# A decoder layer on one core: attention of one batch beside the quantised layer of the batch before it, and a four-slot ring that splits the expert weights

### What is the reference?

```python
x = x + attention(layernorm(x))        # 16 heads of 32, causal, with a linear position bias, softmax
x = x + quantised(layernorm(x), fside, ctx)  # per batch: int8 linear 512->512, silu(gate) * up, int8 linear 256->512
x = x + moe(layernorm(x))              # 32 experts, 8 a token; expert: (silu(x @ w1) * (x @ v1)) @ w2, width 192

def int8_linear(x, w):
    s = sqrt(max(amax(|x|, 0), EPS) / max(amax(|w|, 0), EPS))
    xs, ws = x / s, w * s
    x_scale, w_scale = amax(|xs|, -1) / 127, amax(|ws|, -1) / 127
    return clip(round(xs / x_scale)) @ clip(round(ws / w_scale)).T * x_scale * w_scale.T
```

### What does the change do?

The dense part becomes five stages. A stage holds the attention of batch n and the quantised layer and expert choice of batch n-1, interleaved by hand in each engine's queue; the first has only the former, the last only the latter. Banks 0 to 5 of PSUM belong to the attention, 6 and 7 to the quantised layer. The expert weights come in one packed array and are split in chunks of 128x640 through four slots, 32 chunks a batch (8 experts): ScalarE rounds the high half, GpSimd subtracts for the low one, SyncE loads and stores. ScalarE issues the 16 moves of the high halves of q and k itself, SyncE the 8 of the low ones. An exponential covers one bank (five for a pair of heads, where there were two of 1280 columns). In the expert part no expert is split late, and the lists of the first eight tiles are read one by one.

```diff
-EB = 7
-LATE = E - B * EB
+EB = 8
+SOON = 8
+UNITS = 5
...
+WU = KD * 2 * F
+WE = WU + 2 * D
+SLOTS, CHUNK = 4, WE // 4
+CHUNKS = EB * WE // CHUNK
...
+        p32 = sb("p32", [P, 4, PCOLS], F32)
+        staged = p32[:, :, :].rearrange("p a c -> p (a c)").bitcast(F16)
+        qk_hi, qk_lo = (staged[:, n * 8 * S:(n + 1) * 8 * S].rearrange("p (n s) -> p n s", n=8) for n in range(2))
...
+            def load_chunk(n, j):
+
+                c = j % 4 * CHUNK
+                sp.dma_start(w32[:, j % SLOTS, :], w_up_down[n * EB + j // 4][:, c:c + CHUNK]).then_inc(c_ld[j % SLOTS].sem, 16)
+
+            def chunks(n, js, last):
+
+                for j in js:
+                    sp.wait_ge(c_lo.sem, c_lo.at(n, j + 1))
+                    if j + SLOTS < CHUNKS or not last:
+                        load_chunk(n, j + SLOTS)
+                    c = j % 4 * CHUNK
+                    sp.dma_start(split_w[n * EB + j // 4].rearrange("p (s c) -> p s c", s=2)[:, :, c:c + CHUNK], w16[:, j % SLOTS, :, :]).then_inc(c_st[j % SLOTS].sem, 16)
+
+            def attention_operands(n, which):
+
+                dst, lo_row = ((qop, 64), (kop, 32))[which]
+                sp.wait_ge(qk_lo_ok.sem, qk_lo_ok.at(n, 4 * which + 4))
+                for i in range(HG):
+                    sp.dma_start(dst[lo_row:lo_row + HD, i::HG, :], qk_lo[HD * i:HD * i + HD, 4 * which:4 * which + 4, :]).then_inc(op_ld.sem, 16)
...
+            def chunks_lo(n, js):
+
+                for j in js:
+                    pool.wait_ge(c_hi.sem, c_hi.at(n, j + 1))
+                    nc.gpsimd.tensor_tensor(w16[:, j % SLOTS, 1, :], w32[:, j % SLOTS, :], w16[:, j % SLOTS, 0, :], ALU.subtract).then_inc(c_lo.sem, 1)
...
+            def attention_operands(n, which):
+
+                dst, hi_rows = ((qop, (0, 32)), (kop, (0, 64)))[which]
+                act_e.wait_ge(qk_hi_ok.sem, qk_hi_ok.at(n, 4 * which + 4))
+                for r in hi_rows:
+                    for i in range(HG):
+                        act_e.dma_start(dst[r:r + HD, i::HG, :], qk_hi[HD * i:HD * i + HD, 4 * which:4 * which + 4, :]).then_inc(op_ld.sem, 16)
+
+            def chunks_hi(n, js):
+
+                for j in js:
+                    q, lap = j % SLOTS, j // SLOTS
+                    act_e.wait_ge(c_ld[q].sem, c_ld[q].at(n, lap + 1))
+                    act_e.wait_ge(c_st[q].sem, c_st[q].at(n, lap))
+                    nc.scalar.copy(w16[:, q, 0, :], w32[:, q, :]).then_inc(c_hi.sem, 1)
...
+            def exponentials(n, p, units):
+
+                for u in units:
+                    m = UNITS * p + u
+                    act_e.wait_ge(st_mm.sem, st_mm.at(n, m + 1))
+                    if p > 1:
+                        act_e.wait_ge(pv_mm.sem, pv_mm.at(n, p - 1))
+                    h0 = 2 * p % 4
+                    if u < 4:
+                        dst = p32[:, h0 + u // 2, 512 * (u % 2):512 * (u % 2) + 512]
+                        src = bank[m % 4]
+                    else:
+                        dst = p32[:, h0:h0 + 2, 1024:PCOLS]
+                        src = bank[m % 4].rearrange("p (a c) -> p a c", a=2)
+                    nc.scalar.activation(dst, src, ACT.Exp, scale=float(SCALE)).then_inc(e_ok.sem, 1)
...
+            def stage(b, back, more):
+
+                n = b + 1
+                if more:
+                    columns_hi(n)
+                    chunks_hi(n, (0, 1))
+                    projected(n, (0, 1))
+                    chunks_hi(n, (2, 3))
+                    projected(n, (2,))
+                if back:
+                    shifted(b, 0, 1)
+                if more:
+                    projected(n, (3,))
+                if back:
+                    shifted(b, 0, 0)
+                if more:
+                    attention_operands(n, 0)
+                    chunks_hi(n, (4,))
+                if back:
+                    rounded(b, 0, 1)
+                if more:
+                    projected(n, (4,))
+                if back:
+                    rounded(b, 0, 0)
+                    turned(b, 0, 1)
+                if more:
+                    projected(n, (5,))
+                    chunks_hi(n, (5, 6))
+                if back:
+                    turned(b, 0, 0)
+                    for t in range(NT):
...
+                if more:
+                    chunks_hi(n, range(11, 15))
+                    maxima_rows(n, 0)
+                    chunks_hi(n, range(15, 18))
+                    exponentials(n, 0, range(4))
+                    maxima_rows(n, 1)
+                    exponentials(n, 0, (4,))
+                    chunks_hi(n, (18,))
+                    exponentials(n, 1, range(UNITS))
+                    outputs(n, 0)
+                    chunks_hi(n, (19,))
+                    exponentials(n, 2, range(UNITS))
+                    outputs(n, 1)
+                    chunks_hi(n, (20,))
+                if back:
+                    act_e.wait_ge(x2_ok.sem, x2_ok.at(b, 4))
+                    act_e.dma_start(o_dram[b], x1[:, :, :]).then_inc(out_st.sem, 16)
+                if more:
+                    exponentials(n, 3, range(UNITS))
+                    outputs(n, 2)
+                    chunks_hi(n, (21,))
...
+                if more:
+                    chunks_hi(n, (26, 27))
+                    for g in range(HG):
+                        act_e.wait_ge(norm_ok.sem, norm_ok.at(n, g + 1))
+                        nc.scalar.copy(t_hi[:, g, :], oT[:, g, :]).then_inc(oT_hi_ok.sem, 1)
+                    chunks_hi(n, range(28, 32))
...
+            stage(-1, False, True)
...
             with act_e.Fori(0, B - 1) as b:
-                batch(b, True)
-            batch(B - 1, False)
+                stage(b, True, True)
+            stage(B - 1, True, False)
...
+            def stage(b, back, more, ahead):
+
+                n = b + 1
+                if back:
+                    dve.wait_ge(x1_ok.sem, x1_ok.at(b, 4))
+                    moments(b, 0)
+                if more:
+                    columns_lo(n)
+                if back:
+                    column_maxima(b, range(6))
+                    dve.wait_ge(x3_lo.sem, x3_lo.at(b, 0))
+                    normed(b, 0)
+                if more:
+                    projected(n, (0, 1))
+                if back:
+                    column_maxima(b, range(6, 10))
+                    smoothing(b, 0)
...
+                if more:
+                    row_maxima(n, range(4))
+                if back:
+                    weight_steps_out(b, 1)
+                if more:
+                    row_maxima(n, range(4, 8))
+                if back:
+                    for t in range(NT):
+                        linear_out(b, 1, t)
+                    for t in range(NT):
+                        dve.wait_ge(l_ok.sem, l_ok.at(b, 4 + t + 1))
+                        nc.vector.tensor_tensor(x1[:, t, :], o32[:, t, :], x1[:, t, :], ALU.add).then_inc(x2_ok.sem, 1)
+                    dve.wait_ge(x2_ok.sem, x2_ok.at(b, 4))
+                    moments(b, 1)
+                if ahead:
+                    moments_a(n + 1)
+                if back:
+                    normed(b, 1)
+                if ahead:
+                    normed_a(n + 1)
+                if back:
+                    final_lo(b, range(KD))
+                    route(b)
+                if more:
+                    inverse(n)
+                if back:
+                    route_gates(b)
+                if more:
+                    attention_out(n)
+                if back:
+                    route_rest(b)
+                if more:
+                    residual(n)
...
+            def stage(b, back, more):
+
+                n = b + 1
+                if more:
+                    columns(n, back)
+                if back:
+                    pe.wait_ge(r_read.sem, r_read.at(b, 0))
+                    column_maxima(b, range(6))
+                if more:
+                    projected(n, (0, 1))
+                if back:
+                    column_maxima(b, range(6, 10))
+                if more:
+                    projected(n, (2, 3))
+                if back:
+                    broadcasts(b, 0)
+                if more:
+                    projected(n, (4,))
+                if back:
+                    turned(b, 0, 1)
...
+                if more:
+                    pe.wait_ge(v_ok.sem, v_ok.at(n, 4))
+                    pe.wait_ge(op_ld.sem, op_ld.at(n, 24))
+                    score_maxima(n, range(4))
+                    maxima_rows(n, 0)
+                    score_maxima(n, range(4, 8))
+                if back:
+                    linear(b, 1, (0, 1))
+                if more:
+                    pe.wait_ge(s_max.sem, s_max.at(n, 24))
+                    pe.wait_ge(m_ld.sem, m_ld.at(n, 1))
+                    scores(n, 0, range(4))
+                    maxima_rows(n, 1)
+                    scores(n, 0, (4,))
+                    scores(n, 1, range(UNITS))
```

(187 more changed lines are left out.)

1253 lines of the change are left out of this document (628 added, 625 removed).

### Where does the old version spend its time?

How to read it: one execution, slowest core, us unless ns; L and a number is a source line. 1 busy time by engine, 2 the same in 40 slices (tenths; PEclk the granted TensorE clock), 3 DMA queues, 4 the chain that set the end, 5 groups by cost and what they waited for, 6 DMA issues and landing times. The chain is left out here.

```text
span 1646.6 us, 29604 instructions
## 1 busy us (share of the span) xinstructions
PE 1193.6 (72%) x8392; PEld 673.7 (41%) x8393; DVE 855.4 (52%) x2452; ACT 550.5 (33%) x1042; POOL 911.4 (55%) x670
## 2 busy tenths in 40 slices
PE   0867376596756877568532029898989999999997
PEld 0433243343333343334322015454555555555554
DVE  3253466936669266692676145444544444444453
ACT  2224044050440504405052024343433434334443
POOL 0167435774357753587344626566565666566664
PEclk9989788798887978779755559999999999999999
DMA  8455415553174621755104667878887788877776
GB/s 253 103 198 193 147 39 135 173 191 131 39 160 163 206 100 39 135 192 192 58 1 58 123 190 154 206 177 188 222 190 185 182 216 176 210 131 142 142 138 93
DMA packets 159148, 245.78 MB, mean 149 GB/s; under 512 B 22208, under 2 KB 99200, under 8 KB 159024
## 3 DMA queue, kind: packets, MB, share of 16 engines
q1 hardware_dynamic: 113616, 152.11, 31.6%
q0 software_dynamic: 41104, 84.24, 26.4%
q10 hardware_dynamic: 4352, 8.45, 1.9%
HBM read 142.54 MB, written 90.24 MB: 141 GB/s over the span
## 5 line engine op out<-in xcount | busy, mean ns | idle before, releaser
L1179 POOL DMA_INDIRECT out<-y,idx_s x160 | 254.2, 1588 | 207.6 <-issue 86.9
L1439 PE MATMUL ps<-wbuf,hT 128*128 (+1 forms) x800 | 217.3, 383 | 0.0
L1416 PE MATMUL ps<-wbuf,xT 128*128 x640 | 211.0, 330 | 0.2 <-issue 0.2
L1417 PE MATMUL ps<-wbuf,xT 128*128 x640 | 211.1, 330 | 0.0
L1418 PE MATMUL ps<-wbuf,xT 128*128 x640 | 210.7, 329 | 0.0
L1165 POOL DMA_INDIRECT xg<-x_rows,idx_g x160 | 157.1, 982 | 67.3 <-issue 30.2
L1331 DVE SCALAR_TENSOR_TENSOR h<-th,ps 128x192 f32<-128x192 f32 x160 | 56.5, 353 | 228.0 <-ACT th L1195 227.7
L1195 ACT ACTIVATE th<-ps 128x192 f32<-128x192 f32 x160 | 52.8, 330 | 313.0 <-PE ps L1418 313.0
L389 POOL DMA_INDIRECT table<-pay,pos x128 | 124.6, 973 | 41.7 <-issue 41.7
L406 POOL TENSOR_TENSOR wst<-fw,wscb 128x1536 f16<-128x1536 f32 x28 | 77.1, 2754 | 117.6 <-DMA split_w<-wst 77.5
L1327 DVE COPY xT<-ps 128x1024 f16<-128x1024 f16 x160 | 109.2, 682 | 12.5 <-PE ps L1394 11.9
(11 more groups left out here) (251 smaller groups left out, 2523.8 us busy)
## 6 DMA issues: line engine op xcount, KB each, us to landing
wbuf<-split_w SPq DMA_DIRECT2D x224, 160.0 KB
split_w<-wst SPq DMA_DIRECT2D x28, 768.0 KB, 5.7
split_w<-wst SPq DMA_DIRECT2D x28, 512.0 KB, 4.1
fw<-w SPq DMA_DIRECT2D x28, 384.0 KB, 3.5
fw<-v SPq DMA_DIRECT2D x28, 384.0 KB, 4.6
act<-w SPq DMA_DIRECT2D x28, 256.0 KB, 3.6
act<-w SPq DMA_DIRECT2D x56, 128.0 KB, 3.8
xa<-x_in SPq DMA_DIRECT2D x4, 1024.0 KB, 9.5
```

The lines of the kernel that those rows point to most:

```text
L1179: nc.gpsimd.indirect_dma_start(out, bass.IndirectOffsetOnAxis(ap=idx_s[:, r:r + 1], axis=0), y[:, r, :], None, compute_op=ALU.add).then_in ...
L1416: nc.tensor.matmul(o, hi, w_hi, start=(k == 0), stop=False)
L1417: nc.tensor.matmul(o, hi, w_lo, start=False, stop=False)
L1439: m = nc.tensor.matmul(ps[:, Y + p, :], l, r, start=(n == 0), stop=(n == 4))
```

### How fast was the old version?

| | before |
|---|---|
| three runs | 1648.58, 1653.6, 1667.85 us |
| profiled execution, its span | 1648.46 us, 1646.6 us |
| busy PE, DVE, ACT, POOL | 72%, 52%, 33%, 55% |
| DMA moved | 245.78 MB, mean 149 GB/s |
| mean granted TensorE clock | 0.876 |

### Faster or slower?

The edit cost 0.61% of the run time.

The changed kernel takes 1664.2 us (median of 20 runs, 1657.4 to 1672.3), beside 1654.9 us for the kernel before (20 runs); the ratio is 1.0061, with a 95% interval from 1.0036 to 1.0086. The profiled execution spans 1663.7 us where it was 1646.6 us.

The account below looks back on a forecast made before the run. The prediction took the chain of attention, quantised layer and choice of experts to bound a batch, with two chains side by side giving 165 us a stage. It summed 780 + 671 + 10 = 1461 us, predicting 1460 us (8 in 10: 1400 to 1530).

Parts of the forecast that it names:

- No single engine is full, and a batch is bound by a chain: Dense part: a 209 us batch is bound by the chain attention, quantised layer, choice of experts; PE is busy 144 us.
- A stage of 165 us: Dense part: two chains side by side, ideally near PE's 144 us, estimated at 165 us a stage given in-order queues.
- the sum: Whole kernel: 780 us to the first expert matmul, 671 us of experts and 10 us more give 1461 us.
- ScalarE's added work stays below the others: ScalarE in a stage: 32 copies of about 25 us and 16 issues of about 10 us join its 69 us.
- the way to a slower kernel: ScalarE's in-order queue ties both chains into one: stages of 209 + 35 us, about 1715 us; slower by over 1%: 0.03.
- The first stage ends at 160 us, the last takes 100 us: Dense part's ends: first stage at 160 us, middle stages at 655 us, last, without an attention, at about 755 us.
- the 10 us of earlier start: First stage: its end, about 25 us behind 146 us, comes some 10 us sooner through the start, giving 160 us.
- 25 us of preparation: Between dense and expert parts: without late experts some 25 us, so expert matmuls start near 780 us.
- 671 us of experts and 10 us more: Expert part: keeps its 671 us from 975 us on, plus about 10 us for four more experts through the ring.

### Why was the prediction wrong?

The forecast was 1460 us, and 1664 us were measured. The main cause is that the stage did not get shorter: it takes 212.9 us, where a batch took 208.9 us before. Hiding the choice of experts behind the next attention took a stretch of 26.5 us off the chain, and the work and the order that came with it put 30.5 us back in sum: on average the quantised layer grew by 24.2 us and scores and values by 13.1 us, while attention output and row maxima became 6.8 us shorter. Measured one by one on the changed kernel: issuing the 16 moves from SyncE again shortens the stage by 10.1 us (1628.8 us in all), leaving out the splitting of the weights by 16.3 us (1607.2 us), and putting three of the twelve projections at other places of the queues by 8.9 us (1638.6 us). All three together shorten it by 30.9 us to 182.0 us, and the kernel takes 1566.4 us.

- *No single engine is full, and a batch is bound by a chain.* Right: TensorE is busy 139 us of a 213 us stage, VectorE 127 us.
- *A stage of 165 us.* This step failed, and it is the largest: 3 x (212.9 - 165) = 144 us of the 203 us between the sum and the profiled span. It took the distance from the busiest engine for the measure. But the kernel before already hid the twelve projections in the quantised layer's pauses, so mainly the choice of experts was new to hide; attention output, layer, row maxima and scores still follow one another, and even with the splitting left out, the moves back on SyncE and the three projections moved they add up to 182 us. One reading of the queues in this step was wrong as well: VectorE does not do both quantised linears before the row maxima. It writes out the second one behind them (from 514.7 us in the second stage, the maxima from 488.7 us), at the head of the scores.
- *ScalarE's added work stays below the others.* The sizes were about right: 32 copies of 0.725 us are 23 us (25 forecast), 16 issues 11 us (10 forecast). ScalarE does stay below the others, with 88 us of a stage. That the added work would therefore cost nothing was wrong, since its queue keeps program order. Eight issues stood ahead of the rounding for which TensorE waited 20.1 us (17.4 us with the moves on SyncE), and eight ahead of the chunk copy for which GpSimd waited 9.0 us; VectorE, which needed GpSimd's next result, waited 6.2 us (1.2 us with the moves on SyncE). The forecast named this as the way to a slower kernel and gave it a 3% chance (and 2% to a time within 1%, where the measured one lies). Its price was 35 us a stage over 209; the measured stage is only 4 us over it, since the hidden choice of experts paid for most.
- *The first stage ends at 160 us, the last takes 100 us.* The first reciprocal was at 144.8 us (146.3 us before), so the 10 us of earlier start did not come. With three stages of 212.9 us the last attention's output was ready at 808 us where 655 us was forecast. The last stage took 116 us (808 to 925 us). The forecast of 100 us had no row behind it: in the kernel before, the same work took 104 us (798 to 902 us). It grew although it has no chunk copies and no operand moves: to the counting of experts it took 106.3 us where it was 93.6 us. Some of this is TensorE's clock: the 16 matmuls of the first linear took 6.56 us there at a granted clock of 0.55, so mostly at the lower of its two levels (1.2 GHz), and 3.63 us before at 1.00, the higher one (2.4 GHz). Ahead of them TensorE had waited 14.2 us for the rounding of the weights, and 11.8 us before the change. What lowered the clock there, and what the other 10 us are, was not tried.
- *25 us of preparation.* Nearly right: from the end of the dense part near 925 us to the first expert matmul at 956.3 us it was 31 us, and from the counting of experts to that matmul 41.5 us where it was 87.4 us.
- *671 us of experts and 10 us more.* This step failed too: 707 us were measured from the first expert matmul to the end, 26 us above the 681 us. The early start was lost in the first nine tiles. GpSimd issues 24 of the last 32 table writes behind the first gather, among the other gathers, and TensorE waits 21.2 us for gathered rows, with a granted clock of 0.80 to 0.82 to 1040 us where it was 0.98; the eighth tile starts when it did before, and the ninth, the first that needs the list of all tiles, 14.2 us later. The end is 17.1 us later than before, so at most about 3 us are left for the four more experts that now come through the ring, where 10 us were forecast. No run changed this part, so its cause is read from the trace and not shown by an experiment.

What stays open: how far below 182 us the chain could be brought, for example by row maxima ahead of the second linear's scaling and rounding, was not tried. Nor was the lengthening of the scores' stretch split further; without splitting and issues it fell from 54.6 to 45.2 us. And no run gave the quantised layer back the PSUM banks that the change took from it (it keeps two of eight), or the larger exponentials; both can be part of what stretches the layer and the scores.

The Trainium skill (DMA: Bandwidth & Descriptors, Rules for kernel authors) says that spreading DMAs over several issuing engines brings no bandwidth and only saves the sequencer's issue time. On the issue time the trace agrees: a move held SyncE's queue for about as long (medians 0.61 and 0.62 us) as ScalarE's (0.63 and 0.68 us), so moving it only changes whose queue is held. The bandwidth was not compared.

### What carries over to other kernels?

Before two chains are laid side by side, list what the old schedule already hides; only the rest is new to win. Judge work given to an engine with spare time by its place in that engine's queue: a DMA issue or a copy ahead of a step that others wait for can cost nearly its whole length (here 16 issues of 11 us in all cost 10.1 us a stage). When a stage holds its length after a stretch was removed, cut one period of both kernels at the same points: the stretch that grew names the place to look. And when a part starts earlier, follow its first steps: here a lead of 23 us was lost within eight tiles, while GpSimd's queue still held 16 table writes.

### What was not expected of the hardware?

VectorE and GpSimd slowed each other where both worked on SBUF. In the changed kernel GpSimd's four subtractions behind the attention took 8.19 us (2.05 us each, where most others of the stage took 1.40 us). VectorE's instructions that ran into them, each with two inputs in SBUF, needed 3.69 us for four remainders and 2.41 us for a comparison. GpSimd's timeline, then VectorE's:

```profile
367.51 8.19 POOL L405 TENSOR_TENSOR w<-w 128x640 f16<-128x640 f32 x4 [10.94 <-ACT w L505]
```

```profile
366.07 3.69 DVE L861 TENSOR_TENSOR t_lo<-oT,t_hi 128x512 f16<-128x512 f32 x4
369.69 2.41 DVE L923 TENSOR_TENSOR o<-nth,rank 128x1024 f32<-128x1024 f32 x1
```

With the subtractions left out the same VectorE instructions took 2.49 and 1.22 us:

```profile
357.17 2.49 DVE L862 TENSOR_TENSOR t_lo<-oT,t_hi 128x512 f16<-128x512 f32 x4
359.58 1.22 DVE L924 TENSOR_TENSOR o<-nth,rank 128x1024 f32<-128x1024 f32 x1
```

The longest of the remainders took 1.89 us against 0.69 us, and the reduction that followed, with one input, took 1.22 us in both kernels. But one-input instructions were held too: beside GpSimd's addition of a bias, three casts and scalings of 32 or 4 columns took 1.01, 1.25 and 1.18 us, and 0.17 to 0.18 us in the run without the subtractions, where that addition came earlier.

The Trainium skill (GPSIMD Engine Reference, Specifications) says that GpSimd shares its SBUF interfaces with VectorE and contends with VectorE instructions that run in a 2-port perf mode or have two SBUF inputs. The numbers of the two-input instructions agree; in which mode the three short ones ran, the trace does not show. So work moved to GpSimd is not free for VectorE even where no semaphore ties them.
